# Cluster means with standing weights in four column quadrants, cluster order from the covariance, and a first mixture without VectorE taps

**Profile.** The page is one execution under the profiler, slowest core; times in us unless marked ns, Lnnn a source line. Parts: engine busy times, 40 slices in busy tenths (PEclk is TensorE's granted clock), DMA queues, the critical chain, the costliest instruction groups (busy, mean ns, idle before and its releaser), DMA issues.

```text
span 2279.6 us, 30127 instructions
## 1 busy us (share of the span) xinstructions
PE 2025.4 (89%) x9813; PEld 1132.5 (50%) x9813; DVE 1370.0 (60%) x3216; ACT 1336.8 (59%) x1712; POOL 318.8 (14%) x489
## 2 busy tenths in 40 slices
PE   7979767999999999999999999999999999666654
PEld 2334633455555555555555555555555555555543
DVE  6874366666645665466636664566546663887743
ACT  6652133466666666766666666666667666434653
POOL 0000000011111111111111111111111111222220
PEclk9998677799999999999999999999999999777987
DMA  6642243489999999999999999999999999988999
GB/s 241 251 192 111 113 168 126 180 331 401 396 412 425 412 397 407 416 419 403 395 412 423 409 396 411 425 414 396 407 418 421 399 400 377 399 318 320 424 427 392
DMA packets 119066, 808.37 MB, mean 355 GB/s; under 512 B 11904, under 2 KB 20096, under 8 KB 28800
## 3 DMA queue, kind: packets, MB, share of 16 engines
q1 hardware_dynamic: 84096, 538.02, 58.7%
q10 hardware_dynamic: 34816, 268.44, 28.5%
HBM read 537.99 MB, written 268.44 MB: 354 GB/s over the span
## 4 chain that ended last, share of the span: by engine, by line
PE 64%; DVE 14%; issue 8%; DMA 8%; DVEq 4%; ACT 1%; ACTq 0%; POOLq 0%; SPq 0%; POOL 0%
PE ps L572 31%; PE ps L750 17%; PE ps L592 5%; DVE xres L1175 5%; DMA out<-xres 3%; PE ps L697 3%; PE ps L738 3%; DVEq L1180 2%; DMA xin<-x 2%; DMA out<-xin 2%; DVE prod L831 1%; DVE odds L844 1%; PE ps L704 1%; PE ps L641 1%; PE ps L610 1%
## 5 line engine op out<-in xcount | busy, mean ns | idle before, releaser
L572 PE MATMUL ps<-xin,taps 128*64 128x504 f32 (+1 forms) x4160 | 1033.3, 635 | 19.9 <-DVEq L333 11.9
L1175 DVE SCALAR_TENSOR_TENSOR xres<-ps,scale,xres 128x1024 f32<-128x1024 f32 x464 | 584.3, 1281 | 202.5 <-PE ps L750 141.3
L750 PE MATMUL ps<-interp,pairs 128*128 128x256 f32 x2048 | 518.4, 410 | 95.0 <-DVE xres L1175 38.6
L572 PEld LDWEIGHTS ps<-xin,taps 128*64 128x64 f32 x4160 | 281.0, 138 | 547.2 <-issue 544.7
L454 ACT ACTIVATE junk<-xin 128x2048 bf16<-128x2048 f32 x256 | 487.9, 1906 | 21.2 <-ACTq L486 9.8
L750 PEld LDWEIGHTS ps<-interp,pairs 128*128 128x128 f32 x2048 | 410.6, 206 | 172.3 <-issue 100.0
L523 ACT ACTIVATE xres<-xres,shift 128x2048 f32<-128x2048 f32 x232 | 452.7, 1996 | 40.0 <-DMA xres<-x 32.5
L465 ACT ACTIVATE conv<-ps 128x512 f32<-128x512 f32 x128 | 76.5, 598 | 430.9 <-PE ps L572 381.1
L413 POOL TENSOR_TENSOR interp<-cst 128x1024 f32<-128x1024 f32 x128 | 243.2, 1919 | 522.8 <-PE ps L750 516.1
L513 ACT ACTIVATE pairs<-ps 128x512 f32<-128x512 f32 x256 | 138.7, 593 | 117.1 <-PE ps L738 83.1
L399 POOL TENSOR_TENSOR coef<-mu,ivar 128x16 f32<-128x16 f32 x80 | 17.8, 223 | 1320.5 <-DVEq L849 1320.5
(11 more groups left out here) (188 smaller groups left out, 1205.1 us busy)
## 6 DMA issues: line engine op xcount, KB each, us to landing
xin<-x ACTq DMA_DIRECT2D x128, 2048.0 KB, 14.0
xres<-x SPq DMA_DIRECT2D x200, 1024.0 KB, 14.5
out<-xres SPq DMA_DIRECT2D x200, 1024.0 KB, 6.5
xres<-x SPq DMA_DIRECT2D x32, 960.0 KB, 12.7
out<-xres SPq DMA_DIRECT2D x32, 960.0 KB, 9.2
xin<-x SPq DMA_DIRECT2D x24, 1024.0 KB, 12.7
out<-xin SPq DMA_DIRECT2D x24, 1024.0 KB, 15.3
xres<-x SPq DMA_DIRECT2D x32, 64.0 KB, 13.5
```

The costliest lines, as they stand in the source:

```text
L572: mm = pe.matmul(dst[:, :, 1:] if kx == 0 else dst, taps[:, 2 * t + i, ALL_TAPS.index((ky, kx)), :], tap_input(t, i, ky, kx), start=n == 0 ...
L750: mm = pe.matmul(ps[:, PS_UP + m // 2, (m % 2) * 2 * W:(m % 2 + 1) * 2 * W], pairs[:, m, :], interp[:, 2 * m:2 * m + 2, :].rearrange("c r ...
L1175: m = dve.scalar_tensor_tensor(dst, up[:, at], scale[:, b % 2, 2 * t + i:2 * t + i + 1], dst, ALU.mult, ALU.add)
```

**Old kernel.**

| what | value |
| --- | --- |
| time, median of 3 runs | 2282.49 us (2275.53 to 2283.76) |
| profiled execution | 2281.37 us, span 2279.6 us |
| PE (TensorE matmul) busy | 2025.4 us, 89% |
| PE weight loads busy | 1132.5 us, 50% |
| DVE (VectorE) busy | 1370.0 us, 60% |
| ACT (ScalarE) busy | 1336.8 us, 59% |
| POOL (GpSimd) busy | 318.8 us, 14% |
| DMA | 808.37 MB, 355 GB/s over the span |
| cluster means, PE, line 592 (with the sorted weights, seven images) | 896 records, 119.0 us |
| granted TensorE clock, mean | 0.93 |

**Reference program.**

```python
x = conv_general_dilated(sx, w_down, window_strides=(2, 2), padding=((1, 1), (1, 1)), feature_group_count=c2)
...
labels = _kmeans_labels(xs)              # xs: first image, each channel scaled to 0..1
oh = one_hot(labels, K)
cl_mean = oh.T @ xx / maximum(oh.sum(0), 1.0)[:, None]
order = argsort(cl_mean.std(axis=1))
slabel = argsort(order)[labels]
soh = one_hot(slabel, K)
v5 = einsum('bchw,ck->bkhw', x, soh / maximum(soh.sum(0), 1.0)[None, :])
mu, var = _gmm_fit(v5.reshape(b, K, h * w).transpose(0, 2, 1))
box = take_along_axis(mu.transpose(0, 2, 1), argsort(var.transpose(0, 2, 1), axis=2), axis=2)
y = sigmoid(einsum('bkn,kn->bk', box, w_conv))
pre_up = y[:, slabel][:, :, None, None] * x + x
x = _bilinear_up_x2(repeat(pre_up, 2, axis=1) * w_up[None, :, None, None]) + sx
...
return x + excite(mean(x, axis=(2, 3)))[:, :, None, None]
```

**Modification.** The cluster means are computed with the eight weights (padded to 32 columns) as the stationary operand and 512 pixels as the moving one; four strips go to four quadrants of 32 output partitions, over two rounds. VectorE copies each round out of PSUM, and four matmuls with slices of the identity bring the result back to points on partitions. All of it runs in the first step of an image's mixture, split among the taps of the convolution, where before one strip at a time followed every second step of the image before. The order of the clusters is found from the covariance of the channels with one more round of the k-means products, so the unsorted mean images, their deviations and the permutation go. In each k-means round TensorE makes the counts ahead of the products. The convolution steps between the first mixture's iterations have all nine taps on TensorE, one step in each of the first 12 slots. One product of the EM constants moves from GpSimd to VectorE, and the constants are worked out ahead of the wait for the coefficients.

```diff
@@ -277,17 +281,14 @@
 
         KM_STEPS = 4
         FREE = LEAD - STEPS - KM_STEPS
+        FREE_SLOTS = 2 + EM_ITERS
 
         def conv_steps(n):
             if n >= 0:
                 return range(n + LEAD, min(n + LEAD, LAST - 1) + 1)
-            k = n + STEPS
+            k = min(n + STEPS, FREE_SLOTS)
             first = STEPS + KM_STEPS
-            return range(first + FREE * k // STEPS, first + FREE * (k + 1) // STEPS)
-
-        def split_count(step):
-
-            return step if step < STEPS else step - KM_STEPS
+            return range(first + FREE * k // FREE_SLOTS, first + FREE * min(k + 1, FREE_SLOTS) // FREE_SLOTS)
 
...
@@ -392,13 +393,13 @@
             for t in range(TILES):
                 pool.memset(xin[:, t, :, 0, :], 0.0)
             pool.memset(lterm[:, :, K:K + 1], 0.0)
+            pool.memset(mean_w[:, :, :], 0.0)
             pool.drain().then_inc(pads_ready, 1)
 
             def em_coefficients(b, it):
                 pool.wait_ge(em_mix, (EM_ITERS + 1) * b + it + 1)
                 pool.tensor_tensor(coef[:, :, 0:K], mu[:, :, 0:K], ivar[:, :, :], ALU.mult)
                 pool.tensor_scalar(coef[:, :, K:2 * K], ivar[:, :, :], -0.5, None, ALU.mult)
-                pool.tensor_tensor(lterm[:, :, 0:K], mu2[:, :, :], ivar[:, :, :], ALU.mult)
                 pool.drain()
                 pool.tensor_tensor(cdiff[:, :], coef[:, 1, :], coef[:, 0, :], ALU.subtract)
                 pool.drain().then_inc(em_coef, 1)
...
@@ -577,21 +578,29 @@
 
             def add_dve_taps(g):
                 b, s, t = place(g)
-                pe.wait_ge(acc_ready, split_count(g) + 1)
+                pe.wait_ge(acc_ready, g + 1)
                 for i in range(2):
                     mm = pe.matmul(half(g, i), cst[:, C_SEL:C_SEL + G],
                                    acc[:, t, i, :].rearrange("c (r w) -> c r w", w=WC), start=False, stop=True)
                 mm.then_inc(conv_ps, 1)
 
-            def means(bank, b, weights, strips):
-                for s in strips:
-                    for q in range(CN // P):
-                        c = s * (CN // P) + q
-                        at = strip_at(b, s) * CN + q * P
-                        for t in range(TILES):
-                            m = pe.matmul(ps[:, bank, c * K:(c + 1) * K], conv[:, t, at:at + P],
-                                          weights[:, t, :], start=t == 0, stop=t == TILES - 1)
-                return m
+            def wide_products(b, r):
+
+                for g in range(4):
+                    at = strip_at(b, 4 * r + g) * CN
+                    for t in range(TILES):
+                        m = pe.matmul(ps[QUAD * g:QUAD * (g + 1), PS_T + r, :], mean_w[:, t, :],
+                                      conv[:, t, at:at + CN], start=t == 0, stop=t == TILES - 1)
+                m.then_inc(wide_ps, 1)
+
+            def wide_pick(b, r):
+
+                pe.wait_ge(wide_taken, 2 * b + r + 1)
+                dst = ps[:, PS_SMALL, 0:CHUNKS * K].rearrange("p (r g q k) -> p r q g k", r=2, g=4, k=K)
+                for q in range(CN // P):
+                    m = pe.matmul(dst[:, r, q, :, :], wide_means[:, q * P:(q + 1) * P],
+                                  ident.rearrange("p (g k) -> p g k", g=4)[:, :, 0:K], start=True, stop=True)
+                m.then_inc(v_ps, 1)
 
             def turn(q):
 
...
@@ -656,24 +665,21 @@
                 done = early_taps(0, 3)
                 pe.wait_ge(km_up, 1)
                 pe.transpose(ps[:, PS_T + 1, 0:P], gram[:, 0, P:2 * P], ident).then_inc(km_low, 1)
-                for it in range(KM_ITERS + 1):
+
+                for it in range(KM_ITERS + 2):
+                    matrix = gram if it <= KM_ITERS else cov
                     pe.wait_ge(km_dve, 2 * it + 1)
+                    over_channels(PS_T + 1, 0, all_ones, member).then_inc(km_pe, 1)
                     for a in range(TILES):
-                        m = over_channels(PS_SMALL, K * a, lambda t: gram[:, t, a * P:(a + 1) * P], member)
+                        m = over_channels(PS_SMALL, K * a, lambda t: matrix[:, t, a * P:(a + 1) * P], member)
                     m.then_inc(km_pe, 1)
-                    over_channels(PS_T + 1, 0, all_ones, member).then_inc(km_pe, 1)
                     pe.wait_ge(km_dve, 2 * it + 2)
                     over_channels(PS_T, 0, all_ones, kt).then_inc(km_pe, 1)
-                    done = early_taps(done, 3)
-                n = 2 * (KM_ITERS + 1)
-                pe.wait_ge(km_dve, n + 1)
-                over_channels(PS_SMALL, 0, all_ones, member).then_inc(km_pe, 1)
-                pe.wait_ge(km_dve, n + 2)
-                means(PS_T + 1, 0, member_n, range(S)).then_inc(km_pe, 1)
-                for i in range(2):
-                    pe.wait_ge(km_dve, n + 3 + i)
-                    pe.matmul(ps[:, PS_SMALL, 0:K], ones[:, :], part[:, 0, 0:K], start=True, stop=True) \
-                        .then_inc(km_pe, 1)
+                    if it == 1:
+                        pe.wait_ge(km_cov, 1)
+                        pe.transpose(ps[:, PS_T + 1, P:2 * P], cov[:, 0, P:2 * P], ident).then_inc(km_low, 1)
+                    if it <= KM_ITERS:
+                        done = early_taps(done, 3)
                 early_taps(done, KM_STEPS * len(ALL_TAPS))
 
             def mixture_mean(b):
...
@@ -764,17 +767,19 @@
                 if k == 14:
                     excite_out(b)
 
-            def next_means(b, k):
-
-                if k == 2 and b == 0:
+            def image_means(b, n, between):
+
+                if n < 0:
                     pe.wait_ge(km_done, 1)
-                if k <= 12:
-                    pe.wait_ge(em_mix, (EM_ITERS + 1) * b + min(k, 1 + EM_ITERS))
-                else:
-                    pe.wait_ge(params, b + 1)
-                s = k // 2 - 1
-                pe.wait_ge(conv_done, STEPS * (b + 1) + 2 * s + 2)
-                means(PS_SMALL, b + 1, mean_w, (s,))
+                pe.wait_ge(conv_done, STEPS * (b + 1))
+                for r in range(2):
+                    if n >= 0:
+                        pe.wait_ge(tc[r], n + 1)
+                    wide_products(b, r)
+                between(4, 6)
+                wide_pick(b, 0)
+                between(6, 9)
+                wide_pick(b, 1)
 
             first_image()
             k_means()
...
@@ -787,43 +792,40 @@
                     turn_rows(n)
                 if fits and k == 1:
                     mixture_mean(b)
+                def taps_of(lo, hi):
+                    if len(steps):
+                        conv_taps(steps[0], ALL_TAPS, lo, hi)
+
                 if n >= WOVEN:
-                    if len(steps):
-                        conv_taps(steps[0], ALL_TAPS, 0, 2)
+                    if fits and k == 0:
+                        image_means(b, n, taps_of)
                     widen(n)
                     if fits:
                         rest_of_mixture(b, k)
-                    if len(steps):
-                        conv_taps(steps[0], ALL_TAPS, 2, 6)
                     if iterates:
                         block_sums(EM_ITERS * b + k - 2)
-                    if len(steps):
-                        conv_taps(steps[0], ALL_TAPS, 6, 9)
-                    if iterates:
                         mixture_sums(EM_ITERS * b + k - 2)
-                else:
-                    alone = n >= 0
-                    if len(steps):
-                        conv_taps(steps[0], ALL_TAPS if alone else PE_TAPS, 0, 4)
-                    if iterates:
-                        block_sums(EM_ITERS * b + k - 2)
-                    if len(steps):
-                        conv_taps(steps[0], ALL_TAPS if alone else PE_TAPS, 4, 6 if alone else 5)
-                    if iterates:
-                        mixture_sums(EM_ITERS * b + k - 2)
-                    if fits:
-                        rest_of_mixture(b, k)
+                    continue
+                if fits and k == 0:
+                    taps_of(0, 4)
+                    image_means(b, n, taps_of)
                     if n >= 0:
                         widen(n)
-                    if len(steps) and alone:
-                        conv_taps(steps[0], ALL_TAPS, 6, len(ALL_TAPS))
-                    elif len(steps):
-                        add_dve_taps(steps[0])
-                    for g in steps[1:]:
-                        conv_taps(g, PE_TAPS, 0, 5)
-                        add_dve_taps(g)
-                if fits and k >= 2 and k % 2 == 0 and b + 1 < B:
-                    next_means(b, k)
+                    continue
+                more = 6 if n >= 0 else 5
+                taps_of(0, 4)
+                if iterates:
+                    block_sums(EM_ITERS * b + k - 2)
+                taps_of(4, more)
+                if iterates:
+                    mixture_sums(EM_ITERS * b + k - 2)
+                if fits:
+                    rest_of_mixture(b, k)
+                if n >= 0:
```

(191 more changed lines are left out.)

**Effect.** The kernel now needs 1.2% more time.

The changed kernel takes 2309.52 us (2301.26 to 2314.34) where the kernel before takes 2281.84 us on the same chip: ratio 1.0122, 95% interval 1.0087 to 1.0158. It is slower by 1.2%, outside the forecast range and on the other side.

The account below looks back on a forecast made before the run. The prediction took TensorE and DMA transfers to bound the middle and a serial chain the start: 2282 - 24 (middle) - 38 (start) = 2220 us, the end about even. Range 2180 to 2262 us, chance of faster 0.85.

Parts of the forecast that it names:

- TensorE saves some 12 us an image, and the transfers allow 8.6 of that: Middle: cheaper means free some 12 us of TensorE an image, six times; DMA transfers let 8.6 us of it count.
- The 26.96 us of the old means: Middle: taken as the time an image's means took before the change.
- The new products: Middle: 32 passes over 512 columns for an image's means, at most 14.2 us, about 7.4 at paired taps' rate; taken as 11.
- the picks: Middle: 16 passes on TensorE beside the new means products, put at 3.4 us.
- The lump of means in one step costs part of the gain, 4 us an image are left: Middle: means come as one lump in the first step, buffers run dry; 4 us counted, 24 in all.
- The shorter EM chain gives about 10 us back at the end: End: last image's means without taps cost about 10 us more; the shorter EM chain gives about that back.
- The start gets 38 us shorter: Start: some 35 us go, about 22 come; about 2 us saved in each of 12 slots; together 38 us.
- The rival, a clock that stays low in the start with all taps on TensorE: Start: slots take 18 us instead of 13, 12 lose 60 us, lump eats middle's gain: 2300 us; chance of slower 0.07.
- the clock theory: Middle's EM steps, from the experiments' forecasts: waits of TensorE lower its clock, and this makes the slow steps.

**Why the prediction was wrong.**

**The main cause.** The change is 1.2% slower (2309.5 against 2281.8 us) because in the EM steps of the middle TensorE's granted clock falls, and it falls because one small product was moved from GpSimd to VectorE. The start gave 54.4 us, the 96 steps of the middle cost 71.8, the end 10.9. The product lengthens the loop of a step by 0.26 us: output on VectorE, odds, responsibilities, block sums on TensorE, two taps, mixture sums, widening, output. With the cluster means gone from TensorE's stream, that lets TensorE wait 1.06 us for VectorE in a step that was followed; the two taps behind the wait then take 3.48 instead of 2.02 us, at a granted clock of 0.53, they lie in the same loop, and the step grows from 15.6 to 17.2 us. 43 of the 60 EM steps are above 16.5 us, where before none was. Three runs show it. With the product and the order of the constants as before the kernel took 2229.3 us. With that and a product of the same size that nobody reads, it took 2314.5 us. With the change left as it is and idle products put into TensorE's wait, it took 2236.1 us: 73 us less for more work, with the granted clock of a stretch of EM steps at 1.00 (2.4 GHz) instead of 0.90, a mean between 1.2 and 2.4 GHz. The Trainium skill, "TensorE: Matmul & The Clock Gate", section "A second HAM failure mode: psum-queue depth-cycling", tells of a kernel where TensorE "micro-idles between MM groups frequently enough that HAM oscillates" between the two levels (HAM is what sets this clock); these traces agree, at 1.06 us idle in a step of 17.2 us.

**The step that failed: TensorE saves some 12 us an image, and the transfers allow 8.6 of that.** A TensorE busy for 55.38 of 57 us was taken for the limit of the middle, so work taken from it counted as time. And the sum had no term for the moved product or for the clock in the middle: both were put at nothing. The runs show the loop as the limit of an EM step: with seven of eight strips' means of images 2 to 7 left out of the kernel before and nothing in their place, the middle went from 1477.9 to 1461.7 us, 2.7 us an image for 13.7 us of TensorE's work, and an EM step from 15.81 to 15.45 us on average. The rest became waits: TensorE's waits for VectorE in the middle went from 21.9 to 43.6 us, those for inputs from 3.7 to 28.9 us, so that transfers took up a part. Busy time did not show it, since TensorE had work in its gaps that nothing waited for. The product, with the clock that it brought down, and the new order of the constants together made 80 us (2309.5 us with them, 2229.3 us without); 67 of these went with the product alone.

The saving itself was priced from unlike rows. The 26.96 us of the old means were read in the start, at a granted clock of 0.52; in the middle they take 15.6 us an image. The new products (counted as 11) take 3.7 us and the picks (counted as 3.4) 2.2 us, so by these rows TensorE saves 9.8 us: two errors that nearly cancel. (Its whole busy time in the middle, with the constants put back, fell by 6.5 us an image.)

**The lump of means in one step costs part of the gain, 4 us an image are left: too much.** The lump was sized at 11 us of products and measured 3.61 us, but nothing is left: the two first steps of an image grew by 4.3 us (17.95 + 15.14 against 14.91 + 13.87), the ten EM steps, with the constants put back, gave 4.0 us, and the last four steps 0.3 us, as one of them, where TensorE waits for an input, grew by 1.8 us. With the constants put back the middle took 1477.6 us, against 1477.9 before: of the 24 us forecast nothing came even at a full clock. That run's 2229.3 us lie within the forecast range and near 2220 us, but all of the gain is the start's, so the nearness is luck.

**The shorter EM chain gives about 10 us back at the end: failed in its direction.** The chain was taken to be shorter, since the constants no longer stand behind the coefficients. But in these steps the coefficients are already there when VectorE comes to the odds, as it adds the output of the step first; so nothing was hidden. The ten EM steps at the end took 140.8 us against 134.9, the first step there 15.2 against 6.6 us for the lump without taps around it, and the end 361.9 against 351.1 us; with the constants put back it took 353.5 us. Here the order costs more than the product: with the product alone back on GpSimd the ten steps still took 140.3 us, with the order put back too 133.5. Why the order costs that was not tested; part of it may be that more of VectorE's small instructions now run beside GpSimd's, as the last section tells.

**The start gets 38 us shorter: right in mechanism, too small.** It was 54.4 us: 15.6 us up to the order of the clusters and 38.7 us in the first mixture. The order of the clusters was done at 251.6 instead of 267.2 us, and a slot of the first mixture took 9.74 us where 2 us less than about 13 had been counted. The rival, a clock that stays low in the start with all taps on TensorE, did not come: the granted clock of the same 57 us rose from 0.72 to 0.92, with TensorE busy for 50.66 instead of 40.09 us. The clock was thus weighed, but only in the start and not where it could fall.

**What fell of the explanation on the way.** The first form of the clock theory held that taking the means out of TensorE's stream is enough to lower the clock. The kernel before without means kept 1.00. The 0.26 us have to come on top. Had the old means stayed, the product would have cost less: with the old strip means put back and the product left on VectorE, 17 EM steps instead of 43 were above 16.5 us, all among those without a strip in TensorE's wait, and the kernel took 2266.9 us. With the product back and the new order of the constants the kernel is 13 us slower than with both put back (2242.6 against 2229.3 us); in the profiled runs the end is 6.2 us longer and the middle 5.6 us, with five slow EM steps in which TensorE waited 1.21 to 1.25 us.

**What to carry to other kernels.**

Before work is taken from an engine that looks full, take it out altogether once and see what the time does: here 13.7 us an image were worth 2.7. Price work by a row from the stretch in which it will run: the same 128 passes took 27 us at a granted clock of 0.52 and 15.6 us at 1.00. In a loop that goes through several engines, price an instruction moved to another engine by where it lies in the loop, and ask whether TensorE's waits grow by it: here a product of 0.26 us in the loop, made 80 times, cost 85 us through the clock, four times its own length. Where such a wait can't be shortened, idle products in it are a cheap probe, and here a remedy.

**What the hardware showed that was not expected.**

Small waits moved the granted clock. With the constants put back TensorE waits 0.81 us (median) ahead of the block sums, in EM steps of 15.34 us, and the taps behind run at full speed (2.02 us for eight passes) in 59 of 60. In the changed kernel it waits 1.07 us (median), and in the 43 slow steps, 17.2 us long, the same passes take 2.56 to 3.62 us. The wait of a single step does not decide it: in the 17 steps of the changed kernel that were not slow TensorE waited 1.07 us (median) too, as here:

```profile
537.29 1.07 PE L703 MATMUL ps<-resp,feat 128*128 128x16 f32 x8 [1.07 <-DVEq L1103]
538.28 2.02 PE L573 MATMUL ps<-xin,taps 128*64 128x512 f32 x8
```

What decides which steps are slow was not found.

In the last 32 steps small instructions of VectorE take up to ten times as long beside GpSimd's work. With the product alone put back on GpSimd, two instructions of the constants took 1.60 and 1.76 us while GpSimd made its interpolation tables, and 0.18 and 0.17 us where it did not. Five of the ten EM steps there are of either kind; in one of the five beside GpSimd only the second instruction was so long:

```profile
1988.24 3.75 POOL L415 TENSOR_TENSOR interp<-cst 128x1024 f32<-128x1024 f32 x2 [0.18 <-issue]
1988.58 1.60 DVE L834 TENSOR_TENSOR lsum<-lterm,logs 128x18 f32<-128x18 f32 x1 [0.21 <-issue]
1990.26 1.76 DVE L834 TENSOR_TENSOR ldiff<-lsum 128x9 f32<-128x9 f32 x1
```

Column quadrants overlap better than their order in the program suggests. Four passes in a row go to the same quadrant, and yet 32 passes over 512 columns took 3.61 us at a granted clock of 1.00, 0.113 us each, where a single stream at the widening's rate (256 columns in 0.22 us) gives 14.2 us: almost four at a time. The Trainium skill, "TensorE: Matmul & The Clock Gate", section "Part 3: Packing small matmuls — row/col tiling", has matmuls in different column groups run at the same time, with a measured 2.38 times for three; the trace agrees and gives 3.9 times for four.
